# Delta layer of a decoder: block inverse as three chained products by halves, value and gate products in the PSUM of the key products

### What is the reference?

```python
def _L1_attn_ref(hidden_states, w_qkvz, w_ba, conv_w, dt_bias, A_log, norm_weight, w_out):
    ...
    qkvz = hidden_states @ w_qkvz.T
    ba = hidden_states @ w_ba.T
    ...
    # q, k, v: causal convolution of 4 taps, then silu
    yc = jax.nn.silu(yc).transpose(0, 2, 1)
    ...
    beta = jax.nn.sigmoid(b)
    g = -jnp.exp(A_log) * jax.nn.softplus(a + dt_bias)
    ...
    # q and k are divided by their lengths
    def step(S, xs):
        qt, kt, vt, gt, bt = xs
        S = S * jnp.exp(gt)[..., None, None]
        kv = jnp.einsum('bhk,bhkv->bhv', kt, S)
        delta = (vt - kv) * bt[..., None]
        S = S + jnp.einsum('bhk,bhv->bhkv', kt, delta)
        o = jnp.einsum('bhk,bhkv->bhv', qt * scale, S)
        return (S, o)
    ...
    xf = o.astype(jnp.float32) * jax.nn.silu(z.astype(jnp.float32))
    var = jnp.mean(xf * xf, -1, keepdims=True)
    xn = xf * jax.lax.rsqrt(var + NORM_EPS) * norm_weight
    return xn.reshape(B, T, VALUE_DIM) @ w_out.T
```

### What does the change do?

The inverse now takes four sets of products: E, X(I + E) as before, then E times that, and E times the result; VectorE adds the last product to X(I + E). Neither the transpose of E nor E² is formed. Each set is issued as two halves of eight slots, so the copies between two sets go by halves also. The value projections of the next round and the gate products go to units 2 and 3 and follow the other projections directly; they wait for the products of keys and queries to be read, and the inverse waits for the gates to be read. The silu of the values is taken when ScalarE copies their transposes, ahead of which only the convolution is waited for. ScalarE squares keys and queries in one instruction; GpSimd squares no keys. On VectorE one of three convolution steps of the values goes behind the sum I + E, and the first output sum ahead of it.

```diff
-        x0, xT0, ec, ecT, p1, p2 = (L.sb(n, [128, VH, 64]) for n in "x0 xT0 ec ecT p1 p2".split())
-        xT1, xT2 = ecT, ec
+        x0, xT0, ec, p1, xT1, wT = (L.sb(n, [128, VH, 64]) for n in "x0 xT0 ec p1 xT1 wT".split())
+        xT2 = p1
...
+        def projected(i, u):
+
+            return unit(u if i else u % 2)
+
+        def gate_unit(i, h):
+
+            return 2 + h if i else h
...
# TensorE
-            def both_halves(bank, lhsT, rhs):
+            def slot_half(bank, h, lhsT, rhs):
 
                 for row in range(2):
-                    for k in range(HALF):
+                    for k in range(HALF * h, HALF * h + 4):
                         tile64(bank, lhsT, rhs, k, row)
-                        mm = tile64(bank, lhsT, rhs, HALF + k, 1 - row)
+                        mm = tile64(bank, lhsT, rhs, k + 4, 1 - row)
                 return mm
...
-                    pe.wait_ge(s["silu"], 4 * i + 4)
+                    pe.wait_ge(s["conv_done"], 4 * i + 4)
...
+                    for u in range(2, 4):
+                        pe.wait_ge(s["att_made"], 2 * i + u - 1)
+                        project(i + 1, u)
                 if i:
                     for h in range(2):
                         pe.wait_ge(s["normed"], 2 * i - 1 + h)
...
                         turn_output(h)
-                if more:
-                    for u in range(2, 4):
-                        if i:
-                            pe.wait_ge(s["oT_out"], 2 * i - 3 + u)
-                        else:
-                            pe.wait_ge(s["tap"], 4 * i + 3 + u)
-                        project(i + 1, u)
...
                 previous_out(0)
                 pe.wait_ge(s["x0_in"], 128 * i + 128)
                 pe.wait_ge(s["al_made"], 2 * i + 2)
                 pe.wait_ge(s["att_made"], 2 * i + 2)
-                both_halves(4, diagonal(al), within(x0)).then_inc(s["e1_made"], 1)
-                both_halves(6, within(x0), diagonal(al)).then_inc(s["e1T_made"], 1)
-                previous_out(1, 0, 2)
-                pe.wait_ge(s["e1T_out"], i + 1)
-                pe.wait_ge(s["e1_out"], i + 1)
-                both_halves(4, within(ecT), within(ec)).then_inc(s["e2_made"], 1)
+                pe.wait_ge(s["z_out"], 2 * i + 2)
+                if more:
+                    pe.wait_ge(s["tap"], 4 * i + 8)
+                for h in range(2):
+                    slot_half(4, h, diagonal(al), within(x0)).then_inc(s["e1_made"], 1)
+                previous_out(1)
+                next_sums()
                 pe.wait_ge(s["p1_made"], i + 1)
                 pe.wait_ge(s["xT0_in"], 128 * i + 128)
-                both_halves(6, within(p1), within(xT0)).then_inc(s["xT1_made"], 1)
-                next_sums()
-                pe.wait_ge(s["p2_made"], i + 1)
-                pe.wait_ge(s["xT1_out"], i + 1)
-                both_halves(4, within(p2), within(xT1)).then_inc(s["xT2_made"], 1)
-                previous_out(1, 2, 4)
+                for h in range(2):
+                    slot_half(6, h, within(p1), within(xT0)).then_inc(s["xT1_made"], 1)
+                for h in range(2):
+                    pe.wait_ge(s["e1_out"], 2 * i + h + 1)
+                    pe.wait_ge(s["xT1_out"], 2 * i + h + 1)
+                    slot_half(4, h, within(ec), within(xT1)).then_inc(s["wT_made"], 1)
+                for h in range(2):
+                    pe.wait_ge(s["wT_out"], 2 * i + h + 1)
+                    slot_half(6, h, within(ec), within(wT)).then_inc(s["xT2_made"], 1)
                 solve(i)
...
# ScalarE, within a round
-                    A(heads(vt, h), slots(h), ACT.Copy).then_inc(s["v_out"], 1)
+                    A(heads(vt, h), slots(h), ACT.Silu).then_inc(s["v_out"], 1)
...
                 if more:
-                    square_queries(i + 1)
-                    for u in range(2, 4):
-                        silu(i + 1, u)
-                act.wait_ge(s["xT1_made"], i + 1)
-                A(xT1[:], compact(3), ACT.Copy).then_inc(s["xT1_out"], 1)
+                    squares(i + 1)
+                    norm_ln(i + 1)
+                for h in range(2):
+                    act.wait_ge(s["xT1_made"], 2 * i + h + 1)
+                    A(heads(xT1, h), half_out(3, h), ACT.Copy).then_inc(s["xT1_out"], 1)
+                for h in range(2):
+                    act.wait_ge(s["wT_made"], 2 * i + h + 1)
+                    A(heads(wT, h), half_out(2, h), ACT.Copy).then_inc(s["wT_out"], 1)
                 if more:
-                    norm_ln(i + 1)
                     norm_rs(i + 1)
-                act.wait_ge(s["xT2_made"], i + 1)
-                A(xT2[:], compact(2), ACT.Copy).then_inc(s["xT2_out"], 1)
...
# VectorE, within a round
-                    for first in (0, 2) if i else (0,):
-                        for step in range(3):
-                            convolve(i + 1, first, step)
-                v.wait_ge(s["e1_out"], i + 1)
+                    for step in range(3):
+                        convolve(i + 1, 0, step)
+                if i:
+                    if more:
+                        convolve(i + 1, 2, 0)
+                    add(i - 1, 0)
+                    if more:
+                        convolve(i + 1, 2, 1)
+                v.wait_ge(s["e1_out"], 2 * i + 2)
                 V.tensor_tensor(p1[:], ec[:], bc(fold[:], 1, VH), ALU.add).then_inc(s["p1_made"], 1)
...
-                v.wait_ge(s["e2_made"], i + 1)
-                V.tensor_tensor(p2[:], compact(2), bc(fold[:], 1, VH), ALU.add).then_inc(s["p2_made"], 1)
                 if more:
...
+                    convolve(i + 1, 2, 2)
                     for h in range(2):
                         weigh(i + 1, h)
+                for h in range(2):
+                    v.wait_ge(s["xT2_made"], 2 * i + h + 1)
+                    V.tensor_tensor(heads(xT2, h), half_out(3, h), heads(xT1, h), ALU.add).then_inc(s["xT2_out"], 1)
```

More of the change, by code:

```diff
@@ L1019, in layer1_delta @@
             "loaded taps_loaded rest_loaded wp_loaded wz_loaded wo_loaded wo_scaled zeroed const ba gexp gln gate_chain gates_made "
-            "proj tap conv_chain conv_done silu k_squared q_squared sums norm_ln norm_rs norm_out norm_in kq_normed "
+            "proj tap conv_chain conv_done silu squared sums norm_ln norm_rs norm_out norm_in kq_normed "
             "gates_turned gates_out rows_begun rows_out rows_in scanned decay_exp e_made products a_made att_made al_made v_turned v_out "
-            "blk_out blk_in inverse y_out yT_out x0_in xT0_in e1_made e1T_made e1_out e1T_out p1_made e2_made p2_made xT1_made xT1_out xT2_made xT2_out "
+            "blk_out blk_in inverse y_out yT_out x0_in xT0_in e1_made e1_out p1_made xT1_made xT1_out wT_made wT_out xT2_made xT2_out "
             "z_proj z_out u_made u_out r_made vr_made w_made w_out o_made gated gsq gsum g_ln g_rs g_inverted normed "
@@ L1034, in slots, with half_out @@
             return unit(n).rearrange("p (k n) -> p k n", n=128)
+        def projected(i, u):
+            return unit(u if i else u % 2)
+        def gate_unit(i, h):
+            return 2 + h if i else h
         def compact(n):
             return unit(n).rearrange("p (k n) -> p k n", n=64)
+        def half_out(n, h):
+            return ps[:, 2 * n + h, :].rearrange("p (k n) -> p k n", n=64)
         def quarter(n):
@@ L1125, in _ @@
                 if i:
-                    sp.wait_ge(s["e1T_made"], i)
+                    sp.wait_ge(s["e1_made"], 2 * i)
                 sp.wait_ge(s["yT_out"], 16 * i + 16)
@@ L1131, in _ @@
                 if i:
-                    sp.wait_ge(s["xT1_made"], i)
+                    sp.wait_ge(s["xT1_made"], 2 * i)
                 sp.wait_ge(s["y_out"], 16 * i + 16)
@@ L1154, in _ @@
             P = nc.gpsimd
-            def square_keys(i):
-                if i:
-                    pool.wait_ge(s["kq_normed"], 2 * i)
-                pool.wait_ge(s["silu"], 4 * i + 1)
-                P.tensor_tensor(sq[:, 0, :], conv[:, 0, :], conv[:, 0, :], ALU.mult).then_inc(s["k_squared"], 1)
             def scale_out(k):
@@ L1170, in _ @@
             P.memset(y[:, 0:PITCH:BLK + 1], 1.0).then_inc(s["zeroed"], 1)
-            square_keys(0)
             P.memset(x0[:], 0.0).then_inc(s["zeroed"], 1)
@@ L1181, in _ @@
                     P.tensor_tensor(heads(al, h), heads(aT, h), bc(outer[:], 1, HALF), ALU.mult).then_inc(s["al_made"], 1)
-                if i + 1 < ROUNDS:
-                    square_keys(i + 1)
                 if i % 2 == 0 and i:
@@ L1195, in project @@
                     for c in range(DC):
-                        mm = MM(ps[:, 2 * (u % 2) + q, :], wp[:, c, u * 128:(u + 1) * 128], g.xT[:, c, t0:t0 + 512], start=c == 0, stop=c == 1)
+                        mm = MM(projected(i, u)[:, q * 512:(q + 1) * 512], wp[:, c, u * 128:(u + 1) * 128], g.xT[:, c, t0:t0 + 512], start=c == 0, stop=c == 1)
                 mm.then_inc(s["proj"], 1)
@@ L1203, in gate_project @@
                     for c in range(DC):
```

(68 more changed lines are left out.)

### What did one profiled run look like?

The page is one execution under the profiler, slowest core; times in us unless marked ns, Lnnn a source line. Parts: engine busy times, 40 slices in busy tenths (PEclk is TensorE's granted clock), DMA queues, the critical chain, the costliest instruction groups (busy, mean ns, idle before and its releaser), DMA issues. The chain is left out here.

```text
span 2649.7 us, 45005 instructions
## 1 busy us (share of the span) xinstructions
PE 2198.2 (83%) x18407; PEld 1693.0 (64%) x18448; DVE 1812.2 (68%) x3147; ACT 1414.4 (53%) x2265; POOL 338.8 (13%) x164
## 2 busy tenths in 40 slices
PE   7986387999999999999851797999999756887855
PEld 4665355777777777777740457999998533555633
DVE  4766767888877878888669433534444888678487
ACT  3654255666666666666444423545455356455347
POOL 0000111222222222222200230000000001100201
PEclk8998688999999999999975899999999877999977
DMA  3000021222122212122230561111100000000000
GB/s 145 1 1 14 0 81 57 52 58 57 49 61 69 70 49 59 51 61 52 47 120 15 171 178 59 48 22 48 36 32 3 2 13 1 11 1 1 17 1 32
DMA packets 159234, 122.23 MB, mean 46 GB/s; under 512 B 117712, under 2 KB 144976, under 8 KB 152528
## 3 DMA queue, kind: packets, MB, share of 16 engines
q1 hardware_dynamic: 155984, 115.41, 14.4%
q0 software_dynamic: 3072, 4.33, 1.0%
HBM read 102.10 MB, written 17.60 MB: 45 GB/s over the span
## 5 line engine op out<-in xcount | busy, mean ns | idle before, releaser
L1595 DVE SCALAR_TENSOR_TENSOR ctx_chan<-l1a_raw,l1a_cw,ctx_chan 128x1024 f32<-128x1024 f32 x192 | 232.5, 1286 | 20.1 <-ACT ctx_chan L1438 19.1
L1196 PE MATMUL banks<-x_chan,l1a_wp 128*128 128x512 f32 x512 | 230.0, 603 | 5.3 <-DMA l1a_wp<-in_l1a_wp_dram 5.3
L1160 POOL TENSOR_TENSOR l1a_sq<-ctx_chan 128x1024 f32<-128x1024 f32 x16 | 144.3, 9019 | 360.4 <-ACT ctx_chan L1442 360.4
L1196 PEld LDWEIGHTS banks<-x_chan,l1a_wp 128*128 128x128 f32 x512 | 97.8, 194 | 117.0 <-issue 110.6
L2723 PE MATMUL banks<-x_chan,more_weights_ahead 128*128 (+1 forms) x1024 | 121.1, 277 | 2.1 <-ACT l2a_ready L2579 2.1
L2723 PEld LDWEIGHTS banks<-x_chan,more_weights_ahead 128*128 128x128 f32 x1024 | 119.5, 194 | 3.8 <-issue 1.6
L1233 PE MATMUL banks<-l1a_wo,l1a_oT 128*128 128x256 f32 x512 | 121.2, 385 | 0.0
L1181 POOL TENSOR_TENSOR l1a_al<-l1a_aT,l1a_outer 128x1024 f32<-128x1024 f32 x32 | 74.8, 2358 | 323.9 <-DVE l1a_aT L1655 323.9
L1204 PE MATMUL banks<-l1a_wz,x_chan 128*128 128x256 f32 x512 | 115.5, 385 | 0.0
L2743 PE MATMUL banks<-l2a_wo,l2a_oT 128*128 128x256 f32 x512 | 113.2, 379 | 0.0
L1204 PEld LDWEIGHTS banks<-l1a_wz,x_chan 128*128 128x128 f32 x512 | 98.9, 194 | 19.8 <-issue 6.7
(11 more groups left out here) (632 smaller groups left out, 5795.8 us busy)
## 6 DMA issues: line engine op xcount, KB each, us to landing
l1a_sq<-l1a_norm_mem SPq DMA_DIRECT2D x16, 1024.0 KB, 4.6
ctx_tok<-l1a_rows_mem SPq DMA_DIRECT2D x16, 1024.0 KB, 7.0
ctx_chan<-in_ctxT_dram SPq DMA_DIRECT2D x3, 2048.0 KB, 16.7
l1f_wgu<-in_l1f_wgu_dram SPq DMA_DIRECT2D x4, 1408.0 KB, 10.7
moe_sums<-l1x_zero SPq DMA_DIRECT2D x2, 2176.0 KB, 16.9
ctx_tok<-in_ctx_dram SPq DMA_DIRECT2D x2, 2048.0 KB, 11.5
l1a_wp<-in_l1a_wp_dram SPq DMA_DIRECT2D x8, 512.0 KB, 3.7
l1f_wgu<-moe_sums SPq DMA_DIRECT2D x8, 512.0 KB, 7.7
```

Of the source, the lines that this page charges most:

```text
L1160: P.tensor_tensor(sq[:, 0, :], conv[:, 0, :], conv[:, 0, :], ALU.mult).then_inc(s["k_squared"], 1)
L1196: mm = MM(ps[:, 2 * (u % 2) + q, :], wp[:, c, u * 128:(u + 1) * 128], g.xT[:, c, t0:t0 + 512], start=c == 0, stop=c == 1)
L1595: V.scalar_tensor_tensor(t, raw[:, u, :, j:j + S], cw[:, c, j:j + 1], t, ALU.mult, ALU.add).then_inc(s["conv_done" if step == 2 else "conv ...
```

### How fast was the old version?

| | |
|---|---|
| measured time, median of 3 runs | 2643.74 us (2641.07 to 2652.4) |
| span of the profiled execution | 2649.7 us |
| PE busy, share of the span | 2198.2 us (83%) |
| DVE busy | 1812.2 us (68%) |
| ACT busy | 1414.4 us (53%) |
| POOL busy | 338.8 us (13%) |

### What was expected?

TensorE's program order was taken to set the round; 1.9 + 1.4 - 0.7 = 2.6 us per round, about 40 us over fifteen or sixteen rounds, gave 2604 us, range 2586 to 2624 us.

### What happened to the run time?

The kernel now needs 2.4% less time.

The changed kernel takes 2582.11 us (median of 4 runs, 2576.49 to 2587.14), the kernel before 2642.84 us beside it: a ratio of 0.9755, 95% interval 0.9735 to 0.9776, or 61 us less. The prediction was 2604 us with a range of 2586 to 2624 us; the gain is one and a half times the 40 us that were forecast.

A forecast was written before the change was run, and what follows sets the result against it.

The forecast's parts named there:

- TensorE's program order sets the round: Whole round of 61 us: TensorE, busy 58.59 us, sets its length, so matmuls taken out and its waits count nearly in full.
- The new places gain up to 1.43 us a round: Value projections put between key projections and output transposes run through, without the waits of 0.58 and 0.85 us for ScalarE's taps.
- all new waits cost 0.7 us: Per round, 0.7 us estimated for VectorE reaching I + E late, gates leaving PSUM before E, and half-copies following closely.
- The set for E squared is worth 1.9 us: In the inverse, one of five sets of 64 x 64 products leaves each round, saving 1.9 us.
- the wait of 0.76 us ahead of the solve stays in another form: Between inverse and solve, TensorE's wait of 0.76 us was to remain, as VectorE's addition by halves; no gain counted.
- The clock was put at nothing: TensorE's busy time was given at full clock; the sum per round, 1.9 + 1.4 - 0.7, has no clock term.
- The way to the other side: In the inverse, both streams of a half write one bank and lose overlap: round up 5.4 us, about 2730 us; slower 0.05.

### Why was the prediction wrong on the size, and where it was right?

**The cause of the result.** The shorter inverse, together with the order on VectorE that lets it run, brings the gain; the new places of the projections and gates add little. With the old places put back the changed kernel took 2586.13 us, with the new places alone the old kernel took 2638.34 us; the whole change took 2582.11 us, the kernel before 2642.84 us. From the product E to the solve the changed kernel with the old places takes 12.41 us, the kernel before 15.73 us. That kernel also has the squares of the keys on ScalarE. In the kernel before, GpSimd squared them until 848.33 us (838.30 + 10.03), 1.75 us after I + E was ready, and the new order takes the sums of squares ahead of X(I + E), so the order seems to need this move too; that is argued from the trace. What the squares and the new silu are worth by themselves, no run shows.

**"TensorE's program order sets the round, so its matmuls and waits count nearly in full." Half wrong.** TensorE was busy for 58.6 of 61 us, but VectorE was just as late at one point. Two chains run side by side and meet at the product X(I + E): TensorE's projections, gates and outputs up to E, and VectorE's scans and convolution steps up to I + E. Before, both arrived at the same moment: I + E was ready at 846.58 us, and TensorE, whose product for E squared had just ended, began at 846.83 us. Behind that point the products follow one another on TensorE. A set of products issued twice there cost 25 us, 1.6 us a round, although TensorE was waiting for VectorE earlier in the round. Ahead of it, a saving on one engine alone is nearly lost: an earlier I + E alone gave 2641.47 us, and earlier projections alone 2638.34 us, 4 and 6 us less than the kernel before beside them.

**"The new places gain up to 1.43 us a round, and all new waits cost 0.7 us." Too much.** On TensorE the places gained more, 1.84 us (17.32 to 15.48 us from the first projection to the first gate product), and 1.4 us of it came back as a wait for VectorE's I + E, the only one of the expected waits that comes in every round. Net, the round went from 56.6 to 56.3 us by them, and the time by 4 us, which is within the intervals of the two runs. This error made the forecast gain too large; what made it too small is in the next step and in the clock.

**"The set for E squared is worth 1.9 us; the wait of 0.76 us ahead of the solve stays in another form." The step that failed.** The 1.9 us were right, but the inverse as a whole was under-sized. By halves, each copy ran under the other half's products, so the waits of 0.76 and 0.23 us ahead of the solve and the last product went too, and the output product, no longer split in two, took 3.65 us instead of two times about 2 us. That makes 1.9 + 1.0 + 0.3 = 3.2 us; the trace of the changed kernel with the old places shows 3.3 us. The Trainium skill, page "TensorE: Matmul & The Clock Gate", section "Part 3: Packing small matmuls — row/col tiling", says that tiles in different row groups of the array overlap; the trace agrees for halves as well, as a set takes 2.08 us before and after.

**What lets the shorter inverse run was passed over.** The change also takes one step of the values' convolution, two instructions of 1.28 us, out of VectorE's way to I + E. The prediction counted VectorE's lateness as part of 0.7 us for new waits, and did not ask what it would be without this move. With the step put back ahead, everything else as changed, the kernel took 2640.68 us: TensorE then waited 3.7 us a round for I + E instead of 1.4 us, and its clock fell behind that wait. So moving the step alone brought the old kernel 4 us, and all the rest of the change without it 5 us, each against the kernel before beside it; together they bring 61 us.

**The clock was put at nothing, which failed too.** Before, seven of the windows of a round's length showed a granted clock of 0.97; in one of them the half clock fell into the solve and took it from 7.50 to 8.93 us. At that price it is an estimated 10 us in all, 0.7 us a round. With the change the clock was 1.00 from 460 to 1240 us. The clock alone does not make the result: as a mean it was 1.00 too with the new places alone and with the convolution step moved alone, and those kernels were only 6 and 4 us faster.

**The way to the other side did not come.** The prediction priced a loss of overlap, because both streams of a half write one bank, at about 2730 us. A set takes 2.08 us as before. The Trainium skill, page "PSUM — Partial Sum Buffer", section "PSUM bank collisions raise a hardware error", reports that different column tiles may write one bank at once if their partitions are disjoint; the trace agrees.

By round: 3.3 us from the products and waits of the inverse, an estimated 0.7 us from the clock and 1.8 - 1.4 = 0.4 us from the places make the 4.4 us that were measured. The forecast had 1.9 us, nothing and 1.4 - 0.7 = 0.7 us, 2.6 us in all.

### What carries over to other kernels?

Before pricing a saving, find the instruction where two engines' chains meet and ask of each how long before it the other arrives; a saving ahead of that point counts only if both are shortened, one behind it counted nearly in full here. When a change moves a small instruction of another engine as well, price the change without that move: here it decided nearly the whole gain. And when a wait of TensorE grows, add the clock behind it.

### What did the runs show of the hardware that was not expected?

With the convolution step put back ahead of I + E, a wait of 3.56 us on TensorE was followed by a stretch at the lower clock, 1.2 instead of 2.4 GHz (0.66 granted over 5 us): two sets took 2.75 and 2.96 us instead of 2.08 us, so that a wait which grew by 2.3 us lengthened the round by 3.7 us. In the old kernel with the new places and that step behind I + E, the same was seen behind a wait of 2.42 us (a set of 3.54 us). The Trainium skill, page "TensorE: Matmul & The Clock Gate", section "HAM oscillation — how this bites in real kernels", describes a matmul kernel that returns to the lower clock in every step of its loop, at the wait for its data; the trace with the waits of about 3.7 us agrees, as the clock fell in 12 of 13 rounds from 460 to 1240 us.

Less plain is the kernel before, whose clock fell in every other round or so with waits below 1 us, mostly in the solve, while the changed kernel with one wait of 1.39 us in each round kept the full clock. With the places alone, both waits were there (1.45 us and 0.76 us), and the clock was 1.00 as a mean over 460 to 1240 us, with one round at 0.97. What decides it was not isolated here.
